# Local attention in order of token groups, its rows loaded eight head pairs at a time, its maxima rows placed by ScalarE's DMAs

## The chip, the cores and the metric

The kernel runs on all 8 cores of one Trainium2 chip. Two cores share one sequence of the batch of 4: each computes the first half of the network for all 2048 tokens and the second half for its own 1024. There is no exchange between cores. The metric is the device time of the slowest core in microseconds; lower is better.

## The reference, cut to what matters

```python
x = x + _L0_attn_a_ref(_layernorm(x), w_qkv, w_proj, b_proj)   # local attention: 16 heads of 16, |key - query| <= 32
x = x + _L0_ffn_ref(_layernorm(x), CB, SCB, bias)              # one 256x256 product
x = x + _L0_attn_b_ref(_layernorm(x), Wq, Wk, Wv, Wo)          # causal attention with positions
x = x + _L0_ffn_ref(_layernorm(x), CB, SCB, bias)
```

In the local attention every query sees the keys at most 32 tokens away: `valid = (|key_pos - query_pos| <= 32)`, then softmax over them, times the values, heads joined, times `w_proj`, plus `b_proj`. x is 4 x 2048 x 256 f32.

## The kernel before

Five stages follow one another, with a barrier between them. `token_phase` "first" (norm, turn, queries, keys and values), `attention_phase` "window" (the local attention), `token_phase` "middle" (output projection, feed-forward, norm, queries, keys and values of the second attention), `attention_phase` "causal", `token_phase` "last". The change touches the first three.

**First stage.** Eight groups of 256 tokens. For each, PE turns the normed tokens and makes two products of 512 columns (queries, keys) and one of values; ACT rounds the products to f16 (`hi`, L666) and DVE makes the remainders (L606) into a buffer of two groups; SP stores both and the values to DRAM (`q_parts`, `k_parts`, `values`; L506, L510). A buffer is free again when the store of two groups earlier has landed. Rows for the attention are loaded back from DRAM by `load_row` (L146, issued at L158) into `query_rows` and `key_rows`: a partition holds one feature of a head, and each half of the 128 partitions ("side") takes every second head, as pairs. Q_RUNS and K_RUNS say that of each side's four loads two write 16 partitions and two write 32. The sequence is cut at 3/8 and 5/8 (PIECES). Of the first four heads (step k = 0), two pieces are loaded in the first stage, the third at the start of the window stage; the other three steps are loaded in halves during it.

**Window attention.** Sixteen groups (k, g): four steps of four heads, and in each four groups of 512 queries. A list of slots is written out for all engines. For group x: its four jobs of maxima (PE L1220 to L1231, DVE reduction L1392) lie in slot x, then POOL splits the maxima into two f16 halves (L1451 to L1455), PE turns them (L1272), ACT copies them (`copy_top`, L1328) and SP writes them as rows beside the queries by two DMAs (`place_tops`, L1059). Scores come in slot x + 4 (LEAD), with ACT's two exponentials (L1342), the product with values one slot later (L1183), and ACT's copy to `o_sb` (L1318). The first and the last group of the sequence ("edges") need an extra mask matmul for each job (L1225). PE's first maxima wait for the rows of piece one; at the start ACT makes the masks (L1288 to L1293) and DVE the largest weight (L171) from which a scale is found.

Two groups make a span: SP sends its row sums to `sums` (L233) and its products to `at` (L242), DVE inverts the sums (L253), SP stores the inverse to DRAM (L261) and loads it back broadcast (L272), and `scale_span` (L285) multiplies, on POOL for the first six of the eight spans, on DVE for the last two, in the middle stage. Both engines run in order and the lag is short: INVERT_LAG is 1 slot, POOL's is 2. SP issues every DMA of the kernel in one order: row loads, values (L1049), maxima rows, sums, products and inverses.

**Middle stage.** PE's projection (L740) of a token group needs all heads of its tokens, so it waits for seven scaled spans, and for all eight from the fifth group of tokens. DVE adds it to X (L555).

## Time and profile before

| | us |
|---|---|
| median of 3 runs | 523.81 (522.38 to 527.35) |
| profiled execution | 523.48 |
| its span, slowest core (core 0) | 521.7 |
| spans of the other cores | 513.5 to 519.2 |
| first stage | 0 to 64.7 |
| window attention, lead (no scores yet) | 64.7 to 88.4 |
| window attention, to the last copy of products | 88.4 to 183.9 |
| to DVE's first addition of the middle stage | 183.9 to 200.6 |
| middle stage from there | 200.6 to 277.2 |
| causal attention and last stage | 277.2 to 521.7 |

The span runs from the first to the last instruction of the slowest core. Times in the views are microseconds from its start. PE is TensorE, DVE VectorE, ACT ScalarE, POOL GpSimd, SPq the queue of SyncE, on which DMA issues are shown. The busy share of DMA is the mean over the core's 16 DMA engines. An engine's busy time doesn't count waits, nor the issuing of DMAs.

### The profile page before, as it was taken

The page shows a single profiled execution, that of the slowest core. Times are in us where ns is not written, and L with a number is a line of the kernel's source. Part 1 is how long each engine was busy: PE and PEld are TensorE (multiplying, and loading weights), DVE is VectorE, ACT ScalarE, POOL GpSimd, SP SyncE. Part 2 cuts the span into 40 slices and gives each one's busy share as a digit, 9 for nine tenths or more (in the row PEclk, how much of TensorE's full clock was granted, in tenths as well). Part 3 has the DMA queues.
Part 4 walks back from the last instruction along what each step waited for, and adds up shares of the span by engine and source line. Part 5 has one row for each costly group of instructions (what it writes and reads, how often), then busy time and mean ns, then how long its engine had stood idle before and what let it go on. Part 6 is the DMA issues. An engine that isn't in the chain of part 4 may idle for free. (4 is left out here: it accounts for less than half of the span.)

```text
span 521.7 us, 14781 instructions; the slowest of 8 cores (513.5 to 521.7 us)
## 1 busy us (share of the span) xinstructions
PE 424.6 (81%) x5802; PEld 256.2 (49%) x5802; DVE 341.3 (65%) x805; ACT 284.2 (54%) x413; POOL 139.2 (27%) x297
## 2 busy tenths in 40 slices
PE   1689666977877506799996999999999999997666
PEld 0689633555545405699992333333334433433245
DVE  3645354343444005999757889999999999874065
ACT  3457441354264703656541245787777787897523
POOL 1322017321232322754300220222521010000156
PEclk9989955598599958999996559999999999999799
DMA  7778758466734242012565202315001110100012
GB/s 214 172 198 191 207 114 182 95 131 160 141 81 83 57 84 63 10 34 82 138 167 150 69 24 64 94 30 147 4 2 25 24 25 1 25 3 18 18 32 72
DMA packets 57181, 44.76 MB, mean 86 GB/s; under 512 B 14104, under 2 KB 51192, under 8 KB 57112
## 3 DMA queue, kind: packets, MB, share of 16 engines
q1 hardware_dynamic: 57112, 43.82, 34.8%
q8 instruction: 46, 0.75, 0.6%
q14 instruction: 23, 0.19, 0.1%
HBM read 26.95 MB, written 13.11 MB: 77 GB/s over the span
## 5 line engine op out<-in xcount | busy, mean ns | idle before, releaser
L1342 ACT ACTIVATE causal_probs<-causal_s_bank 128x1024 f32<-128x1024 f32 (+3 forms) x160 | 138.9, 895 | 42.4 <-PE causal_s_bank L1121 22.5
L1402 DVE TENSOR_REDUCE causal_part<-causal_m_bank 128x1 f32<-128x512 f32 x192 | 118.8, 682 | 9.4 <-PE causal_m_bank L1240 7.9
L1240 PE MATMUL causal_m_bank<-key_rows,query_rows 48*128 48x512 f16 (+1 forms) x320 | 105.9, 395 | 10.0 <-DVE causal_part L1402 4.7
L1121 PE MATMUL causal_s_bank<-query_rows,key_rows 52*128 52x256 f16 (+3 forms) x640 | 98.8, 267 | 0.9 <-DMA query_rows<-causal_top_rows 0.2
L1189 PE MATMUL causal_o_bank<-causal_probs,causal_V 128*17 128x256 f32 (+3 forms) x1280 | 93.3, 366 | 0.7 <-ACT o_sb L1318 0.6
L1398 DVE CUSTOM_DVE_ANT_0 causal_junk<-causal_m_bank,masks 128x256 bf16<-128x256 f32 (+1 forms) x128 | 63.7, 552 | 6.8 <-PE causal_m_bank L1240 6.3
L1392 DVE TENSOR_REDUCE window_part<-window_m_bank 128x4 f32<-128x512 f32 x64 | 41.0, 683 | 38.2 <-PE window_m_bank L1231 38.2
L1121 PEld LDWEIGHTS causal_s_bank<-query_rows,key_rows 52*128 52x128 f16 x640 | 36.7, 96 | 56.2 <-issue 27.4
L1240 PEld LDWEIGHTS causal_m_bank<-key_rows,query_rows 48*128 48x128 f16 x320 | 27.6, 95 | 42.1 <-DVE causal_part L1402 23.2
L285 POOL TENSOR_TENSOR at<-at,inv 64x1024 f32<-64x1024 f32 (+1 forms) x12 | 21.7, 1806 | 95.9 <-DMA inv<-attn_inv 95.9
L1220 PE MATMUL window_m_bank<-window_mask_m,window_eyes 64*128 64x512 bf16 x64 | 24.1, 494 | 18.3 <-DVE window_part L1392 14.5
L1342 ACT ACTIVATE window_probs<-window_s_bank 128x1024 f32<-128x1024 f32 x32 | 31.9, 1014 | 12.7 <-PE window_s_bank L1158 12.7
L1451 POOL TENSOR_SCALAR causal_neg<-causal_top 128x8 f32<-128x8 f32 x16 | 3.8, 238 | 127.0 <-DVE causal_top L1410 126.6
L1189 PEld LDWEIGHTS causal_o_bank<-causal_probs,causal_V 128*17 128x17 f32 x1280 | 21.8, 96 | 31.3 <-issue 21.1
L776 PE MATMUL first_qk_bank<-first_xT_q,qkv_a 128*128 128x256 f32 x192 | 29.5, 310 | 6.0 <-DVE first_xT_q L589 6.0
L1328 ACT ACTIVATE window_top_rows<-window_m_bank 8x512 f16<-8x512 f32 x16 | 9.4, 586 | 44.8 <-PE window_m_bank L1272 44.8
L1125 PE MATMUL causal_s_bank<-ident_b,causal_mask_k 64*128 64x64 bf16 x256 | 31.9, 199 | 0.0
L776 PEld LDWEIGHTS first_qk_bank<-first_xT_q,qkv_a 128*128 128x128 f32 x192 | 27.2, 215 | 6.6 <-DVE first_xT_q L589 6.6
L740 PE MATMUL middle_y_bank<-proj_a,at 128*128 128x256 f32 x64 | 16.8, 413 | 13.9 <-DVE at L285 13.7
L253 DVE RECIPROCAL sums<-sums 128x32 f32<-128x32 f32 (+1 forms) x16 | 4.8, 300 | 34.3 <-DMA sums<-o_sb 34.0
L606 DVE SCALAR_TENSOR_TENSOR first_parts<-first_qk_bank,fit,first_parts 128x512 f16<-128x512 f32 x16 | 12.0, 751 | 21.9 <-ACT first_parts L666 21.9
L1183 PE MATMUL window_o_bank<-window_probs,window_V 128*17 128x64 f32 x1024 | 21.1, 242 | 4.7 <-ACT o_sb L1318 4.0
(160 smaller groups left out, 722.4 us busy)
## 6 DMA issues: line engine op xcount, KB each, us to landing
window_V<-values SPq DMA_DIRECT2D x16, 272.0 KB, 5.4
values<-first_v_rows SPq DMA_DIRECT2D x8, 272.0 KB, 5.3
values<-middle_v_rows SPq DMA_DIRECT2D x8, 272.0 KB, 3.1
causal_V<-values SPq DMA_DIRECT2D x8, 272.0 KB, 4.5
X<-in_x SPq DMA_DIRECT2D x8, 256.0 KB, 8.3
q_parts<-first_parts SPq DMA_DIRECT2D x8, 256.0 KB, 5.1
k_parts<-first_parts SPq DMA_DIRECT2D x8, 256.0 KB, 5.0
at<-o_sb SPq DMA_DIRECT2D x32, 64.0 KB, 3.3
```

The costliest lines, as they stand in the source:

```text
L285: engine.tensor_tensor(at, at, w["inv"][base:base + HG * D, x % 2, 0:cols.stop - cols.start], ALU.mult).then_inc(w["scaled"], 1)
L776: last = pe.matmul(bank, w[w_qkv][:, w_half, c, i * P:(i + 1) * P], x[:, g % 2, x_half, c, :], start=(p == 0 and not middle), stop=(p == l ...
L1121: last = pe.matmul(bank[:, off:GW], KA[rows, at, PAD + kb * P:PAD + (kb + 1) * P], QA[rows, at, PAD + g * GW + off:PAD + (g + 1) * GW], st ...
L1125: last = pe.matmul(bank[:, off:off + KSTEP], mask_k[all_rows, :], w["ident_b"][all_rows, all_rows], start=False, stop=True)
L1183: last = pe.matmul(o_bank[32 * i:32 * i + VW, n * WQ:(n + 1) * WQ], V[:, g * (GW // WQ) + n, k * HG + i, :], probs[:, n_pv % PROBS, j, n * ...
L1189: last = pe.matmul(o_bank[32 * i:32 * i + VW, off:GW], V[:, kb, k * HG + i, :], probs[:, n_pv % PROBS, j, off:GW], start=first, stop=(u == ...
L1220: pe.matmul(bank[:], eyes[rows, 0:P // WQ].rearrange("p n q -> p (n q)"), mask_m[rows, 1].unsqueeze(1).broadcast_to([SIDE, TG, P]), start= ...
L1240: last = pe.matmul(bank_of("job", i + a)[:, h * n:(h + 1) * n], QA[rows, at + h, PAD + t * P:PAD + (t + 1) * P], KA[rows, at + h, PAD + c ...
L1342: act.activation(probs[:, u % PROBS, HE * half:HE * (half + 1), off:GW], s_bank[:, n_half % 2, :, off:GW], ACT.Exp, scale=exp_scale).then_ ...
L1392: ins = dve.tensor_reduce(part[:, j, t:t + TG, 0], bank[:].rearrange("p (a k) -> p a k", k=P), AX, ALU.max)
L1398: ins = dve.tensor_tensor_reduce(junk[:, n_job % 2, h * n:(h + 1) * n], bank[:, h * n:(h + 1) * n], mask_q[:, BANK - n:BANK], 1.0, LOWEST, ...
L1402: ins = dve.tensor_reduce(part[:, j, t, c:c + 1], bank[:, 0:n], AX, ALU.max)
```

## The change

The window attention goes through its groups in the order (g, k): all sixteen heads of 512 tokens, then the next 512. To that end:

- Queries and keys are stored in DRAM as (feature, side, q, o, half, token), with the weights' columns regrouped in five conversions in place of three, and `load_block` loads 16 partitions, all eight pairs and one piece of the tokens at a time: 12 loads a piece, 36 in all. Piece one is loaded in the first stage with groups 2 to 6, piece two at the start of the window stage, piece three in slots 2 to 5, three loads a slot. Values are loaded once per g for all heads.
- A span is one token group and eight heads. The weights of both projections are placed by rows to match (six loads in place of two, LATE = 11).
- Maxima rows are placed by two DMAs that ACT issues right behind its copy.
- INVERT_LAG is 3 slots, POOL's 4. POOL scales four spans, DVE the other four in the middle stage at its projections 1, 2, 4 and 5; SP loads the inverses of the last two at its steps 2 and 3. The projection of a token group waits for the two spans of its tokens.
- Masks are made by POOL and the largest weight by DVE in the first stage; PE's two small matmuls for it move behind the first maxima.

```diff
+QUERY_PARTS, KEY_PARTS = (0, 0, 1), (0, 1, 0)
+BLOCK_LOADS = SIDES * (len(QUERY_PARTS) + len(KEY_PARTS))
...
-LATE = 7
+LATE = 11
...
+def load_block(queue, w, parts, piece, i, arrived):
+
+
+    side, i = divmod(i, BLOCK_LOADS // SIDES)
+    which, i = divmod(i, len(QUERY_PARTS))
+    dst, src, part = w["rows"][which], parts[which], (QUERY_PARTS, KEY_PARTS)[which][i]
+    row = side * SIDE + D * i
+    first, last = (x * src.shape[-1] // 8 for x in piece)
+    queue.dma_start(dst[row:row + D, :, PAD + first:PAD + last],
+                    src[:, side, :, :, part, first:last].rearrange("d q o t -> d (q o) t")).then_inc(arrived, 16)
...
-    windows = x < WINDOW_SPANS
-    width = SPAN_WIDTHS[not windows]
-    k, first = divmod((x if windows else x - WINDOW_SPANS) * width, S if windows else OWN)
-    if not windows:
+    if x < WINDOW_SPANS:
+        g, half = divmod(x, 2)
+        rows, chunks = slice(half * HG * D, (half + 1) * HG * D), slice(0, KC)
+        cols, inverse = slice(g * BANK, (g + 1) * BANK), w["inverse"][0][x]
+    else:
+        width, n = SPAN_WIDTHS[1], x - WINDOW_SPANS
+        k, first = divmod(n * width, OWN)
         first = CAUSAL_ORDER[k][first // width * 2] // 2 * width
-    heads, cols = slice(k * HG, (k + 1) * HG), slice(first, first + width)
-    return k % 2 * HG * D, heads, cols, w["inverse"][not windows][heads, cols]
+        rows, chunks = slice(k // 2 * HG * D, (k // 2 + 1) * HG * D), slice(k % 2, k % 2 + 1)
+        cols, inverse = slice(first, first + width), w["inverse"][1][n]
+    return w["at"][rows, chunks, cols], inverse, rows
...
-        sp.dma_start(w["at"][base + j * D:base + (j + 1) * D, heads.start // (2 * HG), cols],
-                     w["o_sb"][32 * j:32 * j + D, i, 0:n]).then_inc(w["raw_in"][i], 16)
+        sp.dma_start(at[j * D:(j + 1) * D], w["o_sb"][32 * j:32 * j + D, i, 0:n].rearrange(
+            "p (c n) -> p c n", c=at.shape[1])).then_inc(w["raw_in"][i], 16)
...
+    def placed_a(to, x):
+        x = x.rearrange("(j a k r) n -> a j r k n", j=PAIRS, a=2, k=KC)
+        rows = SIDES * D
+        return [(to[(a * PAIRS + j) * rows:(a * PAIRS + j + 1) * rows], x[a, j]) for a in range(2)
+                for j in range(PAIRS)]
...
+    mask_q, mask_f = mask_views(w, True)
+    pool.wait_ge(w["masks_in"], 16 * 2)
+    for to, x in ((w["mask_k"], mask_f), (w["mask_m"], mask_q)):
+        pool.tensor_copy(to[:].rearrange("p a k -> p (a k)"), x).then_inc(w["window_masks"], 1)
+    for side in range(SIDES):
+        rows = slice(side * SIDE, (side + 1) * SIDE)
+        pool.wait_ge(w["window_masks"], 2 + side)
+        pool.tensor_copy(w["eyes"][rows], w["ident"][rows, rows].unsqueeze(1).broadcast_to([SIDE, BANK // WQ, WQ])
+                         ).then_inc(w["window_masks"], 1)
...
+    SCALED_WITH = (1, 2, 4, 5)
...
+    if first_phase:
+        LOADED_WITH = [range(LOADED_WITH[0].start, NGR - 1)]
...
+                if last_phase:
                     load_inverse(sp, w, spans_done - 1)
...
+                    if middle and t in (2, 3):
+                        load_inverse(sp, w, spans_done - 4 + t)
...
-                if middle:
-                    scale_span(dve, w, spans_done - 2)
...
-                        if middle and stage == "project" and g == NGR // 2 - 1:
-                            scale_span(dve, w, spans_done - 1)
+                        if middle and stage == "project" and g in SCALED_WITH:
+                            scale_span(dve, w, spans_done - len(SCALED_WITH) + SCALED_WITH.index(g))
...
+                        if first_phase and g == NGR - 1:
+                            dve.wait_ge(w["late_in"], 16 * LATE)
+                            largest_of(dve, w, late_weights(w)[0], 1)
...
-                            pe.wait_ge(w["scaled"], spans_done - 1 + (g >= NGR // 2))
+                            pe.wait_ge(w["scaled"], g // 2 * 2 + 2 if middle else spans_done - 1 + (g >= NGR // 2))
...
-    groups = [(k, g) for k in range(STEPS) for g in (range(QG) if windows else CAUSAL_ORDER[k])]
+    groups = ([(k, g) for g in range(QG) for k in range(STEPS)] if windows else
+              [(k, g) for k in range(STEPS) for g in CAUSAL_ORDER[k]])
...
-    INVERT_LAG = 1 if windows else 4
-    FROM, EACH, AHEAD = (1, 4, 2) if windows else (4, 1, 8)
+    INVERT_LAG = 3 if windows else 4
+    FROM, EACH, AHEAD = (2, 3, 2) if windows else (4, 1, 8)
...
+        def inverted_in(n):
+
+            return [x // 2 for x in copied_in(n) if x % 2 and x < GROUPS - 1]
...
+        def place_tops(queue, x):
+
+
+            k, g = groups[x]
+            queue.wait_ge(top_copied, x + 1)
+            for side in range(SIDES):
+                first = side * SIDE + TERM_ROWS
+                rows = top_rows[side * SIDE_TOPS:(side + 1) * SIDE_TOPS, x % 2]
+                queue.dma_start(QA[first:first + SIDE_TOPS, k * PAIRS:(k + 1) * PAIRS,
+                                   PAD + g * GW:PAD + (g + 1) * GW],
+                                rows.unsqueeze(1).broadcast_to([SIDE_TOPS, PAIRS, GW])
+                                ).then_inc(tops_in[x % 2], 16)
...
+                later = ([(0, 0, i) for i in range(BLOCK_LOADS)] * 2 if windows else
+                         [(k, half, i) for k in range(1, STEPS) for half in range(2) for i in range(ROW_LOADS)])
...
-                    for x in placed_in(n):
-                        place_tops(x)
-                    if 0 < n + 1 < QG + 0:
+                    if not windows and u is not None and 0 <= u - (U - 2) < QG:
+                        load_v(u - (U - 2), late=1)
+                    for x in placed_in(n) if not windows else ():
+                        place_tops(sp, x)
+                    if windows and n % QG == 1 and n // QG < QG:
+                        load_v(n // QG)
+                    if not windows and n + 1 < QG:
...
+                    if windows:
+                        for x in inverted_in(n - INVERT_LAG):
+                            store_inverse(sp, w, x)
+                        for x in inverted_in(n - INVERT_LAG - 1):
+                            if x < GROUPS // 2 - 2:
+                                load_inverse(sp, w, x)
...
-                if windows:
-                    turn_largest(pe, w, fit_bank, 1)
-                    share_largest(pe, w, fit_bank, 1)
...
                         if windows and x == HG - SIDES:
+                            turn_largest(pe, w, fit_bank, 1)
+                        if windows and x == 2 * HG - SIDES:
+                            share_largest(pe, w, fit_bank, 1)
                             turn_cb()
...
+                        if windows:
+                            place_tops(act, n)
...
-                if windows:
-                    dve.wait_ge(w["late_in"], 16 * LATE)
-                    largest_of(dve, w, full, 1)
-                    keep_largest(dve, w, fit_bank, 1)
-                    find_fit(dve, w, fit_bank, 1, C ** -0.5)
...
+                    for n in inverted_in(slot - INVERT_LAG):
+                        invert_sums(dve, w, SPAN0 + n)
+                    if windows and slot == 0:
+                        keep_largest(dve, w, fit_bank, 1)
+                    if windows and slot == 1:
+                        find_fit(dve, w, fit_bank, 1, C ** -0.5)
...
-                todo += [(copied_at(min(2 * x + 3, GROUPS - 1)) + 2, 1, x) for x in range(GROUPS // 2 - 2)]
+                todo += [(copied_at(min(2 * x + 3, GROUPS - 1)) + (INVERT_LAG + 1 if windows else 2), 1, x)
+                         for x in range(GROUPS // 2 - (4 if windows else 2))]
...
-        k, q, q_own = parts("k_parts", S), parts("q_parts", S), parts("q_own_parts", OWN)
+        k, q_own = parts("k_parts", S), parts("q_own_parts", OWN)
+        sided_k, sided_q = (nc.dram_tensor(n, (D, SIDES, H // 4, 2, HALVES, S), F16, kind="Internal").ap()
+                            for n in ("sided_k_parts", "sided_q_parts"))
```

## Rows read from the trace of the kernel before

**Rows 1.** Stretches: us, busy us (instructions) by engine, PE clock, DMA share, GB/s.
```profile
0.00:64.70 64.70, 43.99 (x323) 42.88 (x323) 30.98 (x73) 32.15 (x54) 13.69 (x40) 0.97 0.76 195
88.40:183.90 95.50, 73.30 (x2141) 48.74 (x2140) 34.86 (x59) 46.91 (x62) 26.91 (x49) 0.82 0.54 110
200.60:277.20 76.60, 68.72 (x537) 65.40 (x536) 59.63 (x129) 41.54 (x76) 32.05 (x72) 1.00 0.31 85
```

**Rows 2.** Waits between 88.4 and 184 us: total us, times, longest.
```profile
POOL at L285 <- DMA inv<-attn_inv: 35.9, 5, 10.3
DVE sums L253 <- DMA sums<-o_sb: 30.7, 6, 8.6
```

**Rows 3.** Timeline of a quiet window slot: start, duration, instruction [idle before <-releaser].
```profile
149.69 0.59 ACT L1328 ACTIVATE window_top_rows<-window_m_bank 8x512 f16<-8x512 f32 x1 [1.77 <-PE window_m_bank L1272]
150.19 0.57 ACT L1318 ACTIVATE o_sb<-window_o_bank 128x512 f32<-128x512 f32 x1
150.67 1.90 ACT L1342 ACTIVATE window_probs<-window_s_bank 128x1024 f32<-128x1024 f32 x2
...
153.20 1.34 SPq L1059 DMA_DIRECT2D query_rows<-window_top_rows  x2
...
154.07 0.59 ACT L1328 ACTIVATE window_top_rows<-window_m_bank 8x512 f16<-8x512 f32 x1 [1.50 <-PE window_m_bank L1272]
```

**Rows 4.** Timeline of the window attention's lead and first slots.
```profile
67.84 0.58 PE L1220 MATMUL window_m_bank<-window_mask_m,window_eyes 64*128 64x512 bf16 x1
...
78.41 0.61 PE L1220 MATMUL window_m_bank<-window_mask_m,window_eyes 64*128 64x512 bf16 x2 [0.96 <-DVE window_part L1392]
...
83.13 0.58 PE L1220 MATMUL window_m_bank<-window_mask_m,window_eyes 64*128 64x512 bf16 x1 [0.96 <-DVE window_part L1392]
...
88.43 0.61 PE L1152 MATMUL window_s_bank<-window_eyes,window_mask_k 64*128 64x64 bf16 x4
...
90.53 2.11 SPq L158 DMA_DIRECT2D query_rows<-q_parts  x2
...
102.89 0.61 PE L1152 MATMUL window_s_bank<-window_eyes,window_mask_k 64*128 64x512 bf16 x2
```

**Rows 5.** Timeline of the window attention's end and the middle stage's start.
```profile
172.45 0.56 SPq L233 DMA_DIRECT2D sums<-o_sb  x1
...
174.43 0.35 DVE L253 RECIPROCAL sums<-sums 128x32 f32<-128x32 f32 x1 [8.55 <-DMA sums<-o_sb]
...
183.25 0.60 ACT L1318 ACTIVATE o_sb<-window_o_bank 128x512 f32<-128x512 f32 x1 [1.30 <-PE window_o_bank L1183]
...
188.85 0.58 SPq L272 DMA_DIRECT2D inv<-attn_inv  x1
...
191.29 0.56 SPq L233 DMA_DIRECT2D sums<-o_sb  x1
...
195.64 1.22 DVE L285 TENSOR_TENSOR at<-at,inv 64x1024 f32<-64x1024 f32 x1 [4.21 <-DMA inv<-attn_inv]
...
200.59 0.69 DVE L555 TENSOR_TENSOR X<-middle_y_bank,X 128x512 f32<-128x512 f32 x1 [2.21 <-PE middle_y_bank L740]
```

**Rows 6.** Stretches with stores alone (61 to 64) and row loads alone (92 to 94).
```profile
61.00:64.00 3.00, 0.24 (x3) 0.04 (x1) 0.32 (x1) 0.60 (x1) 0.00 (x0) 0.96 1.02 303
...
92.00:94.00 2.00, 2.00 (x39) 1.23 (x38) 0.88 (x2) 0.00 (x0) 0.00 (x0) 0.50 1.01 156
```

**Rows 7.** DMA issues between 290 and 300 us: KB each, median us to landing.
```profile
key_rows<-k_parts SPq DMA_DIRECT2D x2, 128.0 KB, 2.5
key_rows<-k_parts SPq DMA_DIRECT2D x2, 64.0 KB, 2.5
```

**Rows 8.** Timeline of the first stage: its first row loads, ACT's last-but-one query conversion.
```profile
40.07 0.81 SPq L158 DMA_DIRECT2D query_rows<-q_parts  x2
...
58.40 0.69 ACT L666 ACTIVATE first_parts<-first_qk_bank,fit 128x512 f16<-128x512 f32 x1 [0.84 <-PE first_qk_bank L776]
```

160 lines of the change are left out of this document (83 added, 77 removed).

## Prediction, before the changed kernel was run

> **What bounds the kernel now.** I read the table of stretches first [rows 1]. The core's span is 521.7 us. The token stage before the window attention takes 64.7 us, with the DMA engines busy 76% of it. The window attention runs until 183.9, the middle token stage until about 277, and after that the change touches nothing, so only the first 277 us matter. Between 88.4 and 183.9 no engine is full: PE 73.3 of 95.5 us, ACT 46.9, DVE 34.9, DMA 0.54. That is a stage made of waits, and the list of waits says which [rows 2]: POOL stands 35.9 us for the inverse sums to come back from DRAM before it can scale (its next splitting of maxima is queued behind), and DVE stands 30.7 us for the row sums before a reciprocal (its next maxima are queued behind). Both are in-order engines that wait in the middle of a slot for a DMA issued only one slot earlier.
>
> A quiet slot shows what the stage could be [rows 3]: ACT's copy of the maxima rows starts at 149.69 and the next one at 154.07, so 4.38 us a slot at full clock. ACT in it: 0.59 + 0.57 + 1.90 = 3.06 us. SP's two placements take 1.34 us. While PE still has its half clock (0.50 until past 100) a slot is PE's: the scores of the first slot start at 88.43 and those of the fourth at 102.89, 14.5 us for three [rows 4]. From 102.89 to the last copy's end at 183.85 it takes 81.0 us for 12 slots with a turn of maxima and 4 without, where 4.4 us apiece would be some 60.
>
> At the seam [rows 5] the last copy ends at 183.85, the next stage starts at 191.29, DVE stands 4.21 us for an inverse before it scales span 6 (195.64; the first projection waits for that), and DVE's first addition to X is at 200.59: 16.7 us after the last copy.
>
> **The change, part by part**, against the profiled execution's own 523.48 us (span 521.7; the median of the runs shown is 523.81, so the two can be taken as one).
>
> *1. Row loads, ahead of the attention.* Heads leave the first stage in another order, so that one load carries 16 partitions times all eight pairs. The bytes stay: 6.29 MB. Before, 5/8 of the first four heads' rows (0.98 MB) were moved during the first stage; now it is 3/8 of all (2.36 MB in 12 loads of 196,608 B), and the first maxima need all 12. What is a load worth? In a backlog of row loads the engines were full (1.01) at 156 GB/s, in a backlog of stores full (1.02) at 303 [rows 6]. And a load of 64 KB landed in 2.5 us like one of 128 KB [rows 7]: by K_RUNS the first writes 16 partitions and the second 32. So time goes with the bytes per partition row, not with the bytes. In the mix of before two thirds of the bytes went to 32 partitions; if 16 have half the rate of 32, 156 GB/s gives 16 alone 156 x 2/3 = 104 GB/s. All new loads have 16. One costs 196,608 / 104 = 1.9 us, all 12 cost 22.7 us (before: 0.98 MB / 156 = 6.3 us). Bounds: 7.8 us at the stores' 303, 15.1 at 156. I take 104, which fits both rows.
>
> The row shows the mixed backlog at 156 GB/s. The Trainium skill (SBUF — State Buffer, Door 1: The DMA port swizzle) says that sixteen neighbouring partitions reach 4 of SBUF's 16 DMA ports of some 27.2 GB/s each. By that page, as an estimate, the 12 loads would take 21.7 us; by the row's 156 unchanged, 15.1. It speaks against loads of 16 partitions, and the landings of [rows 7] agree with it.
>
> Stores of a token group are 803 KB, 2.65 us at 303 GB/s. The queue, first come first served, from the first load at about 40.6 [rows 8]: two loads to 44.4, stores 47.0, two loads 50.8, stores 53.5, three loads 59.2, stores 61.8, two loads 65.6, stores 68.3, three loads 74.0. The fifth group's stores land 3 us after ACT's conversion of 58.40 wants their buffer; that lies under the same wait. With 1.5 us for landing and about 0.5 for the smaller late-weight loads and five conversions in place of three, the first maxima start at 76.0 and not at 67.84 [rows 4]: **+8.2 us**. The 3 us that masks, weights' maxima and the fit take ahead of the first maxima today (64.7 to 67.84) move to POOL's and DVE's idle time in the first stage; here they gain nothing, since the loads come last. If the loads were fast, they would be 2.5 us.
>
> *2. Order by token group.* All four of the first groups now lie at the edge of the sequence and have an extra mask matmul each. Two plain pairs of maxima and a turn took 78.41 to 83.13 = 4.72 us; two edge pairs and a turn, up to scores that wait for no bank, 83.13 to 88.43 = 5.30 us [rows 4]. With that bank wait it would be about 6.2. Two more such slots in the lead: **+3.0 us** (1.2 to 3). The lead is 23.6 us, first scores at 99.6. The same edges are taken off later slots, where PE isn't what ends a slot.
>
> *3. Loads during the attention.* Second piece: 12 x 131,072 B / 104 = 15.1 us, from about 78 to 93.5; it is wanted at about 100. Values 1.11 MB at 303: 3.7, to 97; wanted one slot after the first scores. Third piece 22.7 and more values 3.7: to 123.6, landed 125. Group 8's maxima want it at 99.6 + 14.5 + 4.95 + 1 = 120: **+5 us** (0 to 8).
>
> *4. Maxima rows placed by ACT; lags.* ACT's slot becomes 3.06 + 1.34 + its wait for its own copy and gaps, some 0.5: 4.9 to 4.95 us, more than the 4.38 of today's quiet slot, so ACT bounds the slot. No row shows an issue by ACT. Bounds for the two: nothing, and 2.11 us, what two loads cost SP under backlog [rows 4]; I take SP's 1.34 for the same form. The inverse now has three slots (14.8 us) to DVE and two more for POOL; landings of sums (172.45 to 174.43, at most some 5 us) and the 6.8 us of an inverse load (188.85 issue, 195.64 use) lie inside them [rows 5]. Fewer spans are left to POOL (4, not 6). So slots 7 to 15 take 9 x 4.95 = 44.5, plus the 5 of part 3; slot 16 with its last turn 4.95; two slots with exponentials and copy alone 3.2 each; the last unit to its copy 4.9: together 65.8 in place of 81.0, **-15.2 us** with those 5 us in it. The last copy ends at 76.0 + 23.6 + 14.5 + 65.8 = 179.9, 4.0 us earlier.
>
> *5. Seam.* Today POOL's wait for the last inverse ends the stage 7.4 us after the last copy. Now it is SP, which after the 14th copy sends span 6 (some 3 us), stores span 5's inverse, waits for that to land (2 to 4 us by the landing of the sums) and stores span 6's: 2 to 5 us after the last copy with the barrier, I take 4.0: **-3.4 us**. Projections of the first tokens need spans 0 to 3 only, scaled long since; DVE is then bound by the last sums (issue 0.6, landing 2.0 [rows 5], reciprocal 0.35, memset 0.96): first addition 4.4 us after the start and not 9.3: **-4.9 us**.
>
> *6. Middle stage.* DVE scales four spans inside its loop where it was one: 3 x 1.22 = 3.7 us. DVE is busy 59.6 of 76.6 us there, PE 68.7 [rows 1]; early groups hide a part: **+2.5 us** (0 to 3.7). SP's two loads of inverses go out at its steps 2 and 3, two groups ahead of use.
>
> Sum: -4.0 - 3.4 - 4.9 + 2.5 = -9.8: 523.5 - 9.8 = 513.7, **514 us**.
>
> **Rivals.** *A: the loads aren't slow.* If they run at 156 to 303 GB/s, the first maxima come at 66 to 70 and part 3's wait is gone: some 11 us better, 503. For: single landings are mostly fixed time. Against: [rows 6, 7].
>
> *B: the loads cost the whole gain.* Backlog until 125 also delays values, sums and products, and the late conversions pull at the first stage. At 80 GB/s the 12 loads take 29.5 us, 7 more, and the third piece another 7: 514 + 8 (part of it overlaps) = 522, no change. For: the busy share of 0.76 already; the landings' slope over bytes is steep. Against: 156 GB/s was measured full.
>
> *C, the other side: ScalarE's issue.* A placement holds the in-order ACT, with exponentials and output copies behind it, and PE waits for both. Decides from +1.1 us a slot (9.8 / 9 slots). If backlog holds ACT as it held SP, or twice as long, the pair costs 3.4 us instead of 1.34: 9 x 2.0 = 18 more, 532 us. For: 2.11 us at 90.53 is such a hold. Against: that queue was its own and full; ACT's carries 8 KB pieces only, and after 125 there is no backlog.
>
> **How the numbers follow.** Chances: forecast 0.48 (507 to 519), A 0.21, B 0.20, C 0.11. The time is that of the likeliest. The range takes A with a quiet slot of 4.4 us and B fully, and a little of C: 501 to 527. About 1% (5 us) is what a measurement can tell from no change; below 518.6 lie A and nearly all of the forecast: 0.66; within 1%: B and a rest, 0.24; slower: 0.10.
>
> **What would show it.** Part 1: the window stage's first maxima at 74 to 78, ended by a wait for a load of query or key rows, DMA share near 1.0 from 45 on at 100 to 200 GB/s; at 68 or less part 1 is wrong. Part 3: a PE wait for rows of about 5 us near 120. Part 4: copies of maxima rows 4.9 us apart, no wait for sums on DVE or for inverses on POOL, and between the copy and the next output copy some 1.4 us of ACT issuing. Part 5: first addition 8 to 9 us after the last copy. Part 6: middle stage 2 to 3 us longer from its first addition on. The prediction is wrong above all if 16-partition loads have another rate than 104 GB/s.

## The result and the profile after

The changed kernel takes 531.73 us (median of 4 runs, 530.42 to 534.71), the kernel before in the same session 525.58: a ratio of 1.0113, 95% interval [1.0075, 1.0151]. That is 1.1% slower, where 514 us had been forecast and 501 to 527 as the range. Ratios, here and below, leave out executions in the chip's slower state, mostly such in which the cores of one die ran at a lower granted clock; medians do not. The profiled execution took 531.22 us; its slowest core is core 1 with 529.3 us, the others 517.5 to 528.7.

A single core is a poor yardstick here, so the next table has means over the eight cores of each profiled execution, read from their timelines: when the first maxima start, and then how many us pass to each next milestone. "Copy" is ACT's copy of a group's products to `o_sb` (its start; for the last one, its end). "Gaps" are PE's idle times of 1.5 us or more between 66 and 185 us that the timeline puts down to issue (no semaphore), in us a core. The other rows belong to the experiments.

| kernel | first maxima | to first scores | to copy 1 | to copy 4 | to copy 12 | to last copy | to next stage | to first addition | to causal attention | gaps |
|---|---|---|---|---|---|---|---|---|---|---|
| before | 67.0 | 20.6 | 13.9 | 17.4 | 46.7 | 13.2 | 7.0 | 8.7 | 77.1 | 2.4 |
| after | 69.0 | 24.6 | 19.7 | 14.2 | 46.7 | 10.5 | 8.6 | 6.6 | 79.1 | 7.2 |
| before_act | 66.7 | 20.6 | 14.7 | 16.2 | 48.0 | 12.0 | 7.1 | 9.5 | 77.1 | 3.0 |
| paced | 66.8 | 24.6 | 12.8 | 18.4 | 48.5 | 10.6 | 9.2 | 6.6 | 79.1 | 8.6 |
| tops_sp | 67.5 | 24.6 | 11.6 | 18.7 | 44.7 | 12.5 | 8.8 | 7.3 | 78.9 | 8.2 |
| vspread | 68.7 | 24.6 | 12.8 | 17.1 | 46.2 | 11.2 | 8.7 | 7.5 | 78.8 | 3.3 |
| rows32 | 66.8 | 24.8 | 16.1 | 13.4 | 46.4 | 10.4 | 8.8 | 7.4 | 78.9 | 7.1 |
| lag1 | 70.1 | 24.6 | 19.8 | 14.2 | 51.3 | 10.6 | 4.0 | 7.2 | 79.1 | 7.4 |
| seam | 69.1 | 24.6 | 19.4 | 14.0 | 46.9 | 10.8 | 3.9 | 3.8 | 79.1 | 7.2 |
| seam_lag1 | 67.4 | 24.6 | 19.5 | 14.2 | 50.3 | 10.7 | 0.9 | 3.1 | 79.2 | 7.2 |
| all4 | 68.2 | 24.6 | 12.5 | 15.7 | 46.5 | 11.4 | 3.0 | 3.3 | 79.5 | 2.8 |
| all4_sp | 67.5 | 24.6 | 11.9 | 16.8 | 44.0 | 14.6 | 1.7 | 3.7 | 79.1 | 4.2 |
| all4_sp_lag1 | 68.8 | 24.6 | 12.2 | 16.5 | 47.3 | 16.2 | 0.9 | 3.2 | 78.9 | 4.6 |
| no_edges | 66.9 | 18.6 | 17.1 | 19.8 | 47.0 | 11.1 | 8.5 | 7.1 | 79.1 | 10.8 |
| before_copy | 67.5 | 20.6 | 13.1 | 16.8 | 48.6 | 14.7 | 7.1 | 9.0 | 77.3 | 1.7 |
| before_copy4 | 66.9 | 20.6 | 13.2 | 16.3 | 63.5 | 18.2 | 6.8 | 9.5 | 77.4 | 9.0 |

Before and after differ by +2.0 at the first maxima, +4.0 in the lead, +5.8 to the first copy, -3.2, 0.0 and -2.7 to the last, +1.6 and -2.1 at the seam, +2.0 in the middle stage: 7.3 us later at the causal attention. What follows is not longer than before: the mean span grew by 6.4 us (517.3 to 523.7). The same stretches as in [rows 1], now on core 1 (columns: us, busy us and instructions of PE, PEld, DVE, ACT, POOL; PE clock, DMA share, GB/s):

```profile
0.00:65.19 65.19, 44.58 (x323) 43.47 (x323) 32.31 (x76) 31.46 (x54) 15.26 (x44) 0.95 0.85 198
94.83:187.89 93.06, 70.50 (x2133) 47.93 (x2132) 34.65 (x58) 46.73 (x62) 22.11 (x47) 0.79 0.49 91
203.97:283.09 79.12, 69.06 (x528) 66.09 (x529) 63.02 (x133) 42.19 (x77) 33.74 (x72) 0.96 0.31 85
```

PE has the same work as before, at a mean clock of 0.79 where it was 0.82. The waits of core 1 between 94 and 188 us, which answer to [rows 2] (us in total, times, longest):

```profile
POOL at L301 <- DMA inv<-attn_inv: 18.5, 3, 8.5
DVE sums L269 <- DMA sums<-o_sb: 13.6, 2, 10.1
PE window_o_bank L1272 <- issue: 6.9, 3, 3.4
ACT window_top_rows L1409 <- DMA query_rows<-window_top_rows: 3.7, 1, 3.7
PE window_s_bank L1239 <- DMA query_rows<-window_top_rows: 3.1, 1, 3.1
PE window_m_bank L1320 <- issue: 2.5, 1, 2.5
PE window_s_bank L1239 <- issue: 2.4, 1, 2.4
```

The old two waits are shorter. On the mean of the eight cores, from the first scores to the last copy, POOL's fell from 32.1 to 21.4 us and DVE's from 26.7 to 11.8. New are a wait of PE and ACT for maxima rows (PE's is 3.0 to 3.5 us on every core), and PE standing 11.8 us on nothing but issue. Where the first comes from shows in SP's and ACT's timeline (start, us, instruction, count):

```profile
72.43 1.24 SPq L156 DMA_DIRECT2D query_rows<-sided_q_parts  x3
...
81.09 3.22 SPq L156 DMA_DIRECT2D key_rows<-sided_k_parts  x3
...
88.55 8.44 SPq L156 DMA_DIRECT2D key_rows<-sided_k_parts  x3
```

```profile
89.13 1.33 ACTq L1099 DMA_DIRECT2D query_rows<-window_top_rows  x2
...
95.55 1.33 ACTq L1099 DMA_DIRECT2D query_rows<-window_top_rows  x2
96.94 2.14 ACT L1425 ACTIVATE window_probs<-window_s_bank 128x1024 f32<-128x1024 f32 x2 [1.42 <-issue]
102.78 0.59 ACT L1409 ACTIVATE window_top_rows<-window_m_bank 8x512 f16<-8x512 f32 x1 [3.70 <-DMA query_rows<-window_top_rows]
```

SP issues all 24 row loads of the second and third piece and four of values in one go. Its code still says three loads a slot, but what held it back was its wait for the copied maxima rows ahead of placing them, in each slot; that wait went to ACT with the placements. The burst keeps the DMA engines at 1.1 until 104 to 114, depending on the core, 128 KB to 544 KB at a time, and the second group's maxima rows, issued at 89.13, reach PE at 102.74. The queues of this core tell where that time goes. From 91 to 99 us ACT's queue (q10) moves nothing, from 99 to 102 its 24 packets of this placement (packets, MB, share):

```profile
q1 hardware_dynamic: 739, 1.00, 110.7%
```

```profile
q1 hardware_dynamic: 277, 0.37, 103.7%
q10 hardware_dynamic: 24, 0.02, 5.4%
```

The first of them starts at 99.6, 10.5 us after the issue, and the last ends at 101.3.

### The profile page after: what moved, and what is told of

The parts are those of the page before. It is cut to its first block and busy times, and to the rows that moved or that the text cites. A ratio compares the mean times of both kernels' runs of the same rounds, so it can differ in the third digit from the quotient of the medians.

```text
span 529.3 us, 14724 instructions; the slowest of 8 cores (517.5 to 529.3 us)
## 1 busy us (share of the span) xinstructions
PE 430.0 (81%) x5802; PEld 259.8 (49%) x5802; DVE 343.3 (65%) x809; ACT 282.2 (53%) x411; POOL 137.9 (26%) x299
## 5 line engine op out<-in xcount | busy, mean ns | idle before, releaser
L1278 PE MATMUL causal_o_bank<-causal_probs,causal_V 128*17 128x256 f32 (+3 forms) x1280 | 94.8, 371 | 0.5 <-ACT o_sb L1399 0.4
L301 POOL TENSOR_TENSOR at<-at,inv 64x512 f32<-64x512 f32 (+1 forms) x10 | 17.0, 1696 | 83.0 <-DMA inv<-attn_inv 83.0
L1309 PE MATMUL window_m_bank<-mask_m,eyes 64*128 64x512 bf16 x64 | 23.5, 483 | 12.2 <-DVE window_part L1470 7.2
L1272 PE MATMUL window_o_bank<-window_probs,window_V 128*17 128x64 f32 x1024 | 21.5, 241 | 10.6 <-issue 6.9
L804 PE MATMUL middle_y_bank<-proj_a,at 128*128 128x256 f32 x64 | 18.9, 451 | 9.4 <-PEq L144 9.4
## 6 DMA issues: line engine op xcount, KB each, us to landing
window_V<-values SPq DMA_DIRECT2D x8, 544.0 KB, 10.4
key_rows<-sided_k_parts SPq DMA_DIRECT2D x12, 192.0 KB, 11.4
```

Source lines behind the costliest of these rows:

```text
L804: last = pe.matmul(bank, at_tile(c, tokens_at(g) * TG + x), w[w_proj][:, c, :], start=(c == 0), stop=(c == KC - 1))
L1272: last = pe.matmul(o_bank[32 * i:32 * i + VW, n * WQ:(n + 1) * WQ], V[:, g * (GW // WQ) + n, i // SIDES * (H // PAIRS) + k * SIDES + i % S ...
L1278: last = pe.matmul(o_bank[32 * i:32 * i + VW, off:GW], V[:, kb, k * HG + i, :], probs[:, n_pv % PROBS, j, off:GW], start=first, stop=(u == ...
L1309: pe.matmul(bank[:], eyes[rows, 0:P // WQ].rearrange("p n q -> p (n q)"), mask_m[rows, 1].unsqueeze(1).broadcast_to([SIDE, TG, P]), start= ...
```

## The experiments

Ratios are to the kernel before, with 95% intervals. Diffs are against the changed kernel unless told otherwise.

**Placement and pacing.** `paced`:

```diff
-                    for x in placed_in(n) if not windows else ():
-                        place_tops(sp, x)
+                    for x in placed_in(n):
+                        if windows:
+                            sp.wait_ge(top_copied, x + 1)
+                        else:
+                            place_tops(sp, x)
```

> The changed kernel, with one wait more: in the window attention SyncE waits, slot by slot, until the maxima rows of that slot's group have been copied, as it had to when it placed them itself; ScalarE still places them. Nothing is left out. Theory (a transfer backlog that the move of the placements set free): in the changed kernel SyncE issues all 24 row loads of the second and third piece and two loads of values in one go between 72 and 97 us, and the second unit's scores wait 3.1 us for maxima rows issued at 89.1 that land near 102.7. With the wait the third piece goes out one slot at a time; the placement then lands within about 4 us of its issue, the wait of 3.1 us on PE and 3.7 us on ScalarE is gone, first scores to first output copy shrink from 19.65 us (mean of the cores) to 14 to 16, and the time falls by 3 to 6 us to some 526 to 529, level with the kernel before. Rival (ScalarE's own queue is slow whatever SyncE does): the placements still land 10 us or more after issue and the time stays at 531 to 533. Second rival (the loads of the third piece were merely moved): PE waits instead for rows of the third piece at group 8's maxima, 3 to 6 us near 125, and nothing is gained.

1.0118 [1.0056, 1.0179]. The wait for maxima rows is gone (12.8 us to the first copy in place of 19.7), and a row load of 192 KB lands faster. DMA issues of core 1 from 70 to 112 us, of after and then of this kernel (KB each, median us to landing):

```profile
query_rows<-sided_q_parts SPq DMA_DIRECT2D x6, 192.0 KB, 15.5
key_rows<-sided_k_parts SPq DMA_DIRECT2D x6, 192.0 KB, 17.6
```

```profile
query_rows<-sided_q_parts SPq DMA_DIRECT2D x6, 192.0 KB, 5.1
key_rows<-sided_k_parts SPq DMA_DIRECT2D x6, 192.0 KB, 6.6
```

But the total did not fall: 4.2 us came back in the next three slots and 1.8 in the eight behind them. No wait for the third piece took their place, as the second rival had it. PE's gaps on issue did, with 8.6 us a core. One from core 4's timeline, which shows no idle engine that PE could be waiting for:

```profile
160.67 0.40 PE L1275 MATMUL window_o_bank<-window_probs,window_V 128*17 128x64 f32 x11
...
166.36 1.58 PE L1275 MATMUL window_o_bank<-window_probs,window_V 128*17 128x64 f32 x51 [5.29 <-issue]
```

A run of 64 equal matmuls breaks off after 11 of them. The same core by stretches (columns as above):

```profile
160.00:164.00 4.00, 1.07 (x30) 0.58 (x29) 1.55 (x3) 1.45 (x2) 0.00 (x0) 1.00 1.12 187
164.00:168.00 4.00, 1.64 (x57) 1.62 (x57) 0.00 (x0) 0.00 (x0) 3.32 (x6) 0.52 0.55 119
```

Two loads of values (1.09 MB) had been issued at 154.6 and the products of a span at 160.3; the DMA engines were full at 160 to 164. Behind the gap the granted clock is at half (1.2 GHz), so a gap costs more than its length; in the changed kernel 17 of 22 such gaps have a mean granted clock under 0.6 in the 2 us behind them.

`tops_sp` gives the placements back to SP (ACT's call of `place_tops` out, SP's `if not windows` out).

> The changed kernel with the placement of the maxima rows given back to SyncE (undoes that one part). Nothing is left out. Theory (backlog): SyncE is paced again by its wait for the copied rows, so the burst of loads is gone and first scores to first output copy shrink from 19.65 us to about 14 to 16; the steady slots, whose inverses now come three slots later, stay at 4.3 us, since SyncE no longer waits for inverses in the middle of a slot; time 526 to 529. Rival (ScalarE's issue is what costs, 1.33 us a pair in each of the 16 slots): besides the lead the slots from the fourth to the twelfth copy shrink too, from 46.7 us by 5 or more, and the time is 520 to 524, clearly under the paced kernel. If neither, the lead and the slots stay and the time is 531.

1.0017 [0.9984, 1.0049]. The first copy as in `paced`, and copies 4 to 12 in 44.7 us in place of 48.5: as the rival had it in part. Who issues matters too, in this pair: 1% less time, and the two intervals do not touch.

`before_act` is the kernel before with ACT issuing the two placements behind its copy; SP keeps its wait.

> The kernel before, with one part of the change alone: ScalarE issues the two placements of the maxima rows right behind its copy, SyncE keeps only the wait for that copy, so that its loads go out as they did. Nothing is left out. Theory: ScalarE's issue costs 1.33 us of ScalarE a slot, and a quiet slot grows from 4.38 us by 0 to 0.3 (ScalarE has 3.06 us of work in it), while SyncE is free 1.35 us earlier for loads and sends; the time stays within 1% of before (521 to 528), and the placements land within 3 to 4 us since there is no burst. Rival (ScalarE's issue is dear, 1.1 us a slot or more, as my third rival in the prediction had it): the slots from the fourth to the twelfth copy grow from 46.7 us to 54 or more, and the time is 533 or more.

0.9976 [0.9946, 1.0006]; copies 4 to 12 took 48.0 us in place of 46.7. With the two comparisons that differ in nothing else (`paced` to `tops_sp`, `all4` to `all4_sp`) ACT's issuing costs 1.3, 3.8 and 2.5 us in eight slots, 0.2 to 0.5 us a slot, by one profiled execution of each. In the kernel before, the total did not rise with it. The dear issue of 1.1 us a slot does not exist, and a quiet slot of the changed kernel shows it:

```profile
123.89 0.57 ACT L1409 ACTIVATE window_top_rows<-window_m_bank 8x512 f16<-8x512 f32 x1
124.49 1.33 ACTq L1099 DMA_DIRECT2D query_rows<-window_top_rows  x2
125.87 0.60 ACT L1399 ACTIVATE o_sb<-window_o_bank 128x512 f32<-128x512 f32 x1 [1.41 <-issue]
126.36 1.94 ACT L1425 ACTIVATE window_probs<-window_s_bank 128x1024 f32<-128x1024 f32 x2
128.17 0.57 ACT L1409 ACTIVATE window_top_rows<-window_m_bank 8x512 f16<-8x512 f32 x1
```

4.28 us from copy to copy, ACT without a pause: not the 4.95 of the prediction, and not more than the 4.38 of [rows 3].

**Do TensorE's instructions wait for the DMA engines?** Both kernels' profiles list a DMA queue that no line of the kernel issues on, with 46 transfers; over 5,802 matmuls and 5,802 weight loads its 0.75 MB are 65 B for each:

```profile
q8 instruction: 46, 0.75, 0.6%
```

So a transfer of 16 KB brings some 126 matmuls with their weight loads, and a slot has some 145. `before_copy` and `before_copy4` add useless transfers to the kernel before, one and four:

```diff
+                    if windows and n == 13:
+                        for i in range(4):
+                            sp.dma_start(w["copy_to"][i], scr["v"][0:1024]).then_inc(copied_sem, 16)
```

> The kernel before, with one useless transfer added: in slot 13 of the window attention (about 150 us, a quiet slot) SyncE issues a copy of 1024 rows of the values tensor (1.11 MB in pieces of 1,088 B, as a load of values has them) from DRAM to a spare DRAM tensor; nothing waits for it but SyncE at the stage's end. Theory (TensorE's own instructions come by DMA and wait behind a burst): the page of the changed kernel shows a queue of kind instruction with 46 transfers of 16 KB, as much as its 11,600 matmuls and weight loads at 64 B; so while the copy keeps the engines full, TensorE stands 2 to 6 us in the middle of a run of matmuls, idle time put down to issue, not to a semaphore; the granted clock is at half for some 8 us after it, and the sums or inverses issued in that stretch land 3 us or more late; copies 4 to 12 take 46.7 us plus 4 to 9, and the time grows by 4 to 8 us. Rival (TensorE's gaps have another cause): only sums and inverses are late; no gap put down to issue at 150 to 160, and the time stays within 1 to 2 us of before.

1.0002 [0.9963, 1.0042]: nothing, as the rival had it. Two cores have a gap 6 to 7 us behind the copy (1.8 and 2.2 us), and the gaps sum to 1.7 us a core. But the dose was small: the share reaches 1.00 to 1.23 in 2 us and no more than 0.89 to 0.94 in 4 us. (`copied_sem` is waited for by SP at the stage's end.) The next expectation puts it at 0.6 to 0.8 for some 6 us, which is too low. So the dose was raised:

> The kernel before with the useless DRAM-to-DRAM copy of 1.11 MB issued four times in a row in slot 13 of the window attention (4.5 MB read and written; one of them kept the engines only 0.6 to 0.8 busy for some 6 us and moved nothing). Theory (TensorE's instructions wait behind a burst when it fills the engines): the DMA share is at 0.9 or more for 15 us or longer, and in that stretch TensorE stands, with nothing it waits for but issue, one to three times for 2 to 6 us, 5 us or more in all on each core, where the kernel before has 2.4 us of such gaps a core over the whole stage; the time grows by 8 us or more, sums and inverses being late too. Rival (such gaps have another cause): the sums of gaps put down to issue stay at 2 to 3 us a core, and only waits for sums, inverses and maxima rows grow.

1.0358 [1.0286, 1.0430], 18 us. Not all of it is gaps: copies 4 to 12 take 63.5 us in place of 46.7, and in them PE's idle time on issue grew from 2.7 to 10.8 us and its wait for maxima rows from 0.3 to 6.8. Each of the eight cores now has a gap of 3.7 us or more behind the copies' issue, 9.0 us a core in all against 2.4. Core 4's timeline and stretches:

```profile
157.04 3.27 SPq L1086 DMA_DIRECT2D copy_to<-values  x4
```

```profile
162.35 0.41 PE L1237 MATMUL window_m_bank<-key_rows,query_rows 48*64 48x128 f16 x14
173.22 0.32 PE L1237 MATMUL window_m_bank<-key_rows,query_rows 48*64 48x128 f16 x2 [10.46 <-issue]
```

```profile
162.00:166.00 4.00, 0.76 (x17) 0.34 (x16) 0.01 (x1) 0.34 (x1) 0.88 (x4) 0.89 0.93 148
166.00:170.00 4.00, 0.00 (x0) 0.00 (x0) 0.00 (x0) 0.00 (x0) 0.00 (x0) 0.50 1.06 174
```

After 14 of 16 equal matmuls, whose operands all lie in SBUF and whose bank was granted at the first of them, PE stands for 10.5 us, and the other engines soon with it. The DMA queues of this core from 162.7 to 173.3 us, that is in the gap (packets, MB, share):

```profile
q1 hardware_dynamic: 77, 1.81, 94.9%
q8 instruction: 1, 0.02, 1.2%
```

One transfer of instructions, beside a queue that fills the engines. When it was moved can be read from the same queues: none from 162.8 to 170.2, one from 170.2 to 172.4.

```profile
q1 hardware_dynamic: 48, 1.11, 91.7%
```

```profile
q1 hardware_dynamic: 11, 0.38, 89.6%
q8 instruction: 1, 0.02, 5.6%
```

It starts at 170.32 and ends at 172.29, and PE goes on at 173.22. The kept traces show the same nearly everywhere. In the sixteen profiled executions of this case PE has 279 gaps of 1.5 us or more, put down to issue, ahead of a matmul that waits for no semaphore, between 66 and 185 us. In 273 of them the end of a q8 transfer lies inside, and PE goes on 0.9 to 2.0 us after it (median 1.5); in the other six it ended 0.3 us or less before the gap. In the changed kernel it is 22 of 22, 1.2 to 1.9 us after. Before each of those 22, PE had started 252 to 483 matmuls and weight loads since the previous transfer's end, about one to two transfers' worth. Chance would not put a transfer's end at the same distance each time. The copies go from DRAM to DRAM and nothing waits for them, so neither a semaphore nor a place in SBUF is what PE stands for. What is left, and fits the times, is the next block of its own instructions.

The Trainium skill (Runtime: NRT & Kernel Launch, Instruction fetch mechanics) fits: an engine's instructions come in blocks of 16 KiB over a DMA queue that its sequencer drives. It calls the cost of a block mostly hidden. Most are hidden in the changed kernel too (22 gaps on eight cores, beside 46 transfers a core in the whole run), but one behind the four copies cost 10.5 us.

`vspread` is `paced` with the values in 16 loads, one a slot:

```diff
...
-                    if windows and n % QG == 1 and n // QG < QG:
-                        load_v(n // QG)
+                    if windows and n < QG * QG:
+                        load_v_part(n)
...
```

> The changed kernel with SyncE paced by the copied maxima rows (as in the earlier run), and the values loaded in 16 loads of 272 KB, one a slot, in place of 8 loads of 544 KB, two together in every fourth slot. Same bytes, nothing left out. Theory (bursts hold TensorE's instructions, sums and inverses): in the paced kernel two value loads issued at 154.6 keep the DMA share at 1.1 until 164; the inverse issued at 153.9 comes at 164.0, the sums issued at 159.7 at 168.2, and TensorE stands 5.3 us in a run of 64 matmuls from 161 to 166 with no semaphore to wait for, then runs at half clock. With the loads spread no stretch of 4 us after 125 has a DMA share over 0.9, gaps of over 2 us put down to issue are gone, POOL's longest wait for an inverse falls from 11.0 to under 6, copies 4 to 12 fall from 48.5 us to 42 to 45, and the time is 3 to 6 us under the paced kernel: 524 to 528. Rival (the gaps come from the edges and the order of the slots): copies 4 to 12 stay at 47 to 49 and the time at 529 to 532.

1.0013 [0.9973, 1.0054]. Gaps 3.3 us a core in place of 8.6, first scores to last copy 87.3 us in place of 90.3. No stretch of 4 us after 126 has a share over 0.79 on any core; copies 4 to 12 take 46.2 us, less gained than the 42 to 45 expected. Two things are in the way. Six gaps of 1.6 to 2.1 us remain between 127 and 142, with shares of 0.28 to 0.55 in them, each ended by a q8 transfer like the others; so full engines are not needed for a short gap. And PE's wait for POOL's halves of the maxima, 0.1 us in the eight slots before, is now 2.5 us, with POOL standing for inverses. Against `paced` it is 1% with the same bytes; the intervals just miss each other.

**The rows.** `rows32` puts the halves outermost in DRAM, and loads a run of halves as 32 partitions:

```diff
...
-    row = side * SIDE + D * i
+    part, n = runs[i]
+    row = side * SIDE + D * sum(n for _, n in runs[:i])
-    queue.dma_start(dst[row:row + D, :, PAD + first:PAD + last],
-                    src[:, side, :, :, part, first:last].rearrange("d q o t -> d (q o) t")).then_inc(arrived, 16)
+    queue.dma_start(dst[row:row + n * D, :, PAD + first:PAD + last],
+                    src[part:part + n, :, side, :, :, first:last].rearrange("p d q o t -> (p d) (q o) t")
+                    ).then_inc(arrived, 16)
...
```

> The changed kernel with the two fp16 halves outermost in the scratch tensor, so that neighbouring halves can be loaded as 32 partitions: 8 row loads a piece in place of 12 (four of 32 partitions, four of 16), the same bytes, and the same groups and slots (2 loads a slot in place of 3). Nothing is left out. Theory (time of a load goes with the bytes of one partition row, 16 partitions being slow): the 8 loads take two thirds of the time of the 12, so DMA share between 40 and 60 us falls from 0.92 to 1.10 to about 0.8, the first stage ends 2 to 3 us earlier (mean 63.3 to about 61), the first maxima come 2 to 4 us earlier, and the backlog after 74 us runs at 155 to 200 GB/s and ends 6 to 10 us earlier, which also takes 2 to 4 us off the wait for maxima rows: 523 to 528 in all. Rival (the bytes cost, not the partitions: 2.36 MB instead of 0.98 MB ahead of the first maxima): GB/s and share stay where they are and the time stays at 530 to 533. Second rival: the store, now with 2-row pieces in three dimensions, gets slower and eats the gain.

1.0052 [1.0020, 1.0084], 0.6% better than the changed kernel, with intervals that overlap slightly. In the burst, over the eight cores and in stretches of 2 us with full engines and under 200 GB/s (so without values), the median is 129 GB/s with rows of 16 partitions alone, and 151 with this mix. As an estimate, if two thirds of the mix's bytes go to 32 partitions, those alone would have 165 GB/s: 16 partitions are slower, but by a fifth and not by the half that the prediction took. The DMA share in the first stage did not fall as expected (about 1.0 to 1.1 from 48 to 64 us in both). The first maxima can't be priced from one execution: in the eight executions of kernels with the changed first stage they start at 66.8 to 70.1, mean 68.2; in four of the old at 66.7 to 67.5, mean 67.0. So the 12 loads cost about 1.2 us, not much against that scatter, and `rows32` with three others of its kind (67.8) gets less than half of that back. What it gains shows behind the burst: 16.1 us to the first copy in place of 19.7.

**The lead.** `no_edges` leaves the lower edge's masks out (`if g in (0, QG - 1)` becomes `if g == QG - 1`, and so for the scores).

> The changed kernel without the masks of the lower edge: in the four groups of the first tokens the one extra mask product per bank of maxima and per bank of scores is left out (so the first 64 queries' scores reach into the padding). Theory (the lead grew by 4.05 us, from 20.59 to 24.64 us between first maxima and first scores, because all four of its groups are edge groups; the prediction said 3.0): the lead falls to 20.5 to 21.3 us and the clock rises no earlier. Rival (half of the growth is the splitting of maxima or other work now in the lead): it falls to 22 to 23.5. The time follows by no more than the difference.

1.0020 [0.9981, 1.0059]. The lead falls by 6.1 us to 18.6, further than expected, as all four of its groups lose their masks and the kernel before has two edge groups in its lead, the first and the fourth. PE's first two pairs of jobs on core 1, of after and then of this kernel:

```profile
70.19 0.60 PE L1309 MATMUL window_m_bank<-mask_m,eyes 64*128 64x512 bf16 x1 [5.00 <-DMA key_rows<-sided_k_parts]
...
73.11 0.60 PE L1309 MATMUL window_m_bank<-mask_m,eyes 64*128 64x512 bf16 x1 [0.87 <-DVE window_part L1470]
```

```profile
70.25 0.61 PE L1309 MATMUL window_m_bank<-mask_m,eyes 64*128 64x512 bf16 x2 [5.64 <-DMA key_rows<-sided_k_parts]
...
72.30 0.61 PE L1309 MATMUL window_m_bank<-mask_m,eyes 64*128 64x512 bf16 x2 [0.87 <-DVE window_part L1470]
```

A pair takes 2.92 us with edge masks and 2.05 without: 1.7 us a group of two pairs. Four groups would give 7.0; `no_edges` gives 6.1, as PE now waits 0.8 us for maxima rows ahead of its first scores. Two more edge groups cost 3.5 of the 4.0 us that the lead grew by. The small matmuls for the scale, which the change moved into the lead (L207, 0.58 us), are about the rest. The burst stands closer to the scores in this kernel, and its gaps are the longest of any but `before_copy4`: between 89 and 108 us every core has one or two of 2.7 to 5.4 us, 10.8 us a core in all, with shares of 1.08 to 1.15 in them. So part of what the masks give is lost again.

**The lags and the seam.** `lag1` sets `INVERT_LAG` to 1.

> The changed kernel with VectorE taking each reciprocal one slot after its sums were issued and not three, and GpSimd scaling two slots later again (undoes the longer lags alone; SyncE follows VectorE's order). Nothing is left out. Theory (the lags do pay, and hide in the total): VectorE waits for sums and GpSimd for inverses inside the slots again, 20 us or more and 30 us or more in sum, copies 4 to 12 take 49 to 53 us in place of 46.7, and the time rises by 3 to 6 us to 534 to 538. Rival (the lags buy nothing here, since a burst makes a transfer later than even three slots): 46 to 48 us and 530 to 533.

1.0056 [1.0016, 1.0097], 531.01 us: not told apart from the changed kernel, whose interval it overlaps. The slots do take 4.5 us more, so the lag works there; and the seam is 4.6 us shorter. The changed kernel's seam on core 1, SP and then DVE:

```profile
188.14 0.57 SPq L288 DMA_DIRECT2D inv<-attn_inv  x1
188.75 0.47 SPq L277 DMA_DIRECT2D attn_inv<-sums  x1
194.52 0.57 SPq L288 DMA_DIRECT2D inv<-attn_inv  x1
195.13 0.47 SPq L277 DMA_DIRECT2D attn_inv<-sums  x1
196.57 0.57 SPq L250 DMA_DIRECT2D sums<-o_sb  x1
```

```profile
188.30 0.35 DVE L269 RECIPROCAL sums<-sums 128x32 f32<-128x32 f32 x1 [7.80 <-DMA sums<-o_sb]
196.65 0.06 DVE L596 MEMSET middle_power<- 128x2 f32 x1 [7.99 <-PEq L144]
202.56 0.35 DVE L269 RECIPROCAL sums<-sums 128x32 f32<-128x32 f32 x1 [5.85 <-DMA sums<-o_sb]
...
203.97 0.63 DVE L614 TENSOR_TENSOR X<-middle_y_bank,X 128x512 f32<-128x512 f32 x1
```

What is made three slots late is still to be made when the last copy is done (187.89): span 5's inverse is stored at 188.75 and SP stands until 194.52 for it to land, only to load it, then stores span 6's; and in the next stage DVE stands 5.85 us for the last sums, issued at 196.57, with its first addition queued behind. On the eight cores the last sums take 4.6 to 6.0 us from issue to the reciprocal. `seam` takes both off the path:

```diff
...
+                if middle:
+                    load_inverse(sp, w, spans_done - 3)
+                    for x in (2, 1):
+                        store_inverse(sp, w, spans_done - x)
...
+                        if middle and stage == "project" and not g:
+                            for x in (2, 1):
+                                invert_sums(dve, w, spans_done - x)
...
-            return [x // 2 for x in copied_in(n) if x % 2 and x < GROUPS - 1]
+            return [x // 2 for x in copied_in(n) if x % 2 and x < GROUPS - (3 if windows else 1)]
...
-                            if x < GROUPS // 2 - 2:
+                            if x < GROUPS // 2 - 3:
                                 load_inverse(sp, w, x)
```

> The changed kernel with its seam eased: the inverses of spans 6 and 7 are made by VectorE behind its first addition in the middle stage and stored by SyncE there, and the inverse of span 5 is loaded there too; so SyncE ends the window stage without waiting for a store to land. Nothing is left out. Theory (part 5 of the prediction was mis-sized because SyncE waits 5.8 us for span 5's inverse to land and VectorE 6 us for the last sums ahead of its first addition): the next stage starts 3 to 5 us after the last output copy in place of 8.6, the first addition comes 3 to 5 us behind that in place of 6.6, of which the middle stage gives 1 to 3 back through later scaling; time 5 us less, 525 to 528. Rival (another engine ends the stage or the scaling is late next): the gain at the seam is under 2 us, or the middle stage takes as much longer.

0.9968 [0.9935, 1.0002], 524.29 us: 1.4% under the changed kernel. Last copy to first addition takes 7.7 us in place of 15.2, and the middle stage gives nothing back. On core 1:

```profile
187.84 0.56 SPq L288 DMA_DIRECT2D inv<-attn_inv  x1
188.45 0.47 SPq L277 DMA_DIRECT2D attn_inv<-sums  x1
```

> The changed kernel with the eased seam (as in the earlier run) and the reciprocals back at one slot after the sums. Nothing is left out. With the seam as it was, the short lag cost 4.5 us between the fourth and the twelfth copy (51.25 in place of 46.71 us) and gave 4.6 us back at the seam (4.0 in place of 8.6 us), so the time stood still. Theory (the long lags pay in the slots and lose the same at the seam only because SyncE must wait there for late inverses): with the seam eased both lags leave 4 us or less between last copy and next stage, and the short lag now costs its 4 to 5 us in full, 528 to 530 against 524. Rival (the slots' loss is worth nothing by itself): same time as with the eased seam alone, 523 to 525.

0.9958 [0.9920, 0.9996], 523.20 us: the same as `seam`. My theory fell. The slots lose 3.5 us and the seam gives 3.7 back even with the waits gone, since with one slot of lag almost nothing is left to do behind the last copy (0.9 us to the next stage).

**Together.** `all4` joins `rows32`, the pacing, `vspread` and `seam`; in `all4_sp` SP places the maxima rows; `all4_sp_lag1` has the lag at 1.

> The changed kernel with four things mended together: 8 row loads a piece with up to 32 partitions, SyncE paced by the copied maxima rows, values in 16 loads of 272 KB one a slot, and the eased seam. Nothing is left out. Theory: the first stage ends 2 us earlier, first scores to first copy take 12 to 13 us in place of 19.65, the gaps put down to issue fall from 7.2 us a core to 2 to 4, seam and first addition gain 7 us, while the faster first copies leave slots 5 to 8 one to three us longer; by the single runs (seam -7.6 us, rows -3, spread values about -2) the time is 515 to 520 us, 1.2 to 2% under the kernel before. Rival (the parts relieve the same waits and do not add up): 521 to 524.

> The same four mended, but with SyncE placing the maxima rows, as in the kernel before. Nothing is left out. Theory: ScalarE's 1.33 us of issuing a slot is on the path of the slots (with SyncE placing, copies 4 to 12 took 44.7 us and with ScalarE, paced, 48.5), so this is 1 to 4 us faster than the version with ScalarE placing: 512 to 518. Rival (SyncE's placements now stand behind its sends and loads, 3 to 4 us of issuing in a slot, and the next scores wait for them): slower than the version with ScalarE placing by 1 to 3 us, and TensorE shows waits for maxima rows.

> The fastest version so far (four things mended, SyncE placing the maxima rows), with the reciprocals one slot after the sums instead of three. Nothing is left out. With the eased seam alone the short lag cost 3.5 us between the fourth and the twelfth copy and gave 3.7 us back between the last copy and the first addition. Theory (the lags only move where the same chain of sums and inverses is waited for): again no difference, 514 to 518, with the slots 2 to 4 us longer and the seam shorter by as much. Rival (with values spread the transfers land within one slot, so the short lag no longer costs anything in the slots): 1 to 3 us faster, 512 to 515. Second rival (the long lag pays once the bursts are gone): 518 to 521.

| kernel | median us | ratio to before |
|---|---|---|
| all4 | 518.25 | 0.9856 [0.9807, 0.9905] |
| all4_sp | 516.07 | 0.9822 [0.9774, 0.9869] |
| all4_sp_lag1 | 515.93 | 0.9819 [0.9779, 0.9859] |

All three beat both kernels, by 1.4 to 1.8% and 2.5 to 2.9%. The intervals of `all4` and `all4_sp` overlap. A third time the lag does not change the time: copies 4 to 12 take 47.3 us in place of 44.0, last copy to first addition 4.1 in place of 5.4. These are from the slowest of the six executions of `all4_sp_lag1` (520.95 us, beside 515.36 for the one of `all4_sp`), so where the rest comes back is not shown.

## Why the prediction was wrong

The step that failed is Part 4's "slots 7 to 15 take 9 x 4.95". The forecast gain of 15.2 us lay in it, and the slots gained nothing: copies 4 to 12 take 46.7 us, 5.8 a slot, as before. The seam (Part 5) was mis-sized by 7.8 us on top of it, while Part 1 had forecast a delay about 7 us longer than the one that came.

- **Part 1, first maxima: +8.2 us predicted, about 1.2 measured** (2.0 in the two profiles). The mechanism was right: PE waits for key rows on every core (3.8 to 7.3 us) and the share is over 1.0. Mis-sized was the rate, 104 GB/s, worked out from one row of mixed loads and a halving taken from the landings of [rows 7]; alone such loads ran at 129. And loads and stores were added up one after another, some 190 GB/s in all from 40.6 to 74.0, while the engines moved 249 GB/s with both at once (mean of eight cores, 48 to 64 us). The Trainium skill (SBUF — State Buffer, Door 1: The DMA port swizzle), by which the prediction estimated 21.7 us for the 12 loads, that is 109 GB/s for 16 partitions, has the order of size; the runs show 129, with several such loads under way at once.
- **Part 2, edges: +3.0 predicted, +4.0 measured**, of which 3.5 are the two more edge groups, as `no_edges` and the timelines show, and the rest is about the small matmuls that the prediction had left out.
- **Part 3, a 5 us wait for the third piece near 120:** it did not come. The backlog was over between 104 and 114 and its price was paid elsewhere: 3.0 to 3.5 us of waiting for maxima rows on every core, and with what followed 5.8 us to the first copy, of which 3.2 came back by the fourth.
  The prediction had put SP's loads into slots, and had not asked what paces SP once its only wait in those slots is moved; the removed wait was the throttle.
- **Part 4, -15.2 us for the slots: the main failure, in the step "slots 7 to 15 take 9 x 4.95".** From first scores to last copy 80.3 us were predicted; 91.0 passed, as in the kernel before (91.2). The quiet slot was even better than forecast (4.28), but the mean over copies 4 to 12 is 46.7 / 8 = 5.8 us in both kernels.
  I had taken all the time above a quiet slot for waits on sums and inverses. Those waits did shrink, and others took their place. PE's idle time in these eight slots (mean of eight cores, idle times over 0.15 us) was 4.3 us for DVE's maxima, 1.3 for POOL's halves, 2.7 on issue and 0.2 for ACT's copy; now it is 1.1, 0.1, 5.7 and 1.4. The large part on issue is gaps without a semaphore, 7.2 us a core from 66 to 185 us where it was 2.4, in the burst and behind the two later pairs of value loads (now 1.09 MB at once, where a pair was 544 KB).
  The gaps in these slots are 4.1 us of it, and the half clock behind them costs about as much again: the eight slots take 4.4, 4.3, 6.7, 7.4, 6.1, 5.1, 7.9 and 4.9 us, with gaps in the third and the seventh, and in the fourth and fifth PE is busy for 7.1 of 7.4 and 5.8 of 6.1 us at a mean granted clock of 0.75 and 0.89.
  That gaps are the whole of it is not shown: with their sum down to 3.3 and 2.8 us (`vspread`, `all4`) the eight slots still take 46.2 and 46.5 us, PE's wait for POOL having come back.
  Also, this stretch was read from core 0 alone, where first scores to last copy took 95.4 us, while the mean was 91.2. And the reading "12 slots with a turn of maxima and 4 without" from 102.89 on does not fit the prediction's own later sum, which counts 13 slots there.
- **Part 5, the seam: -8.3 us predicted, -0.5 measured.** "SP stores span 5's inverse, waits for that to land (2 to 4 us)" was the right step with the wrong size, 5.8 us; and the last sums, issued behind an inverse's load and store at the very start of DVE's wait, landed 4.6 to 6.0 us after their issue and not 2.0. Why landings here take that long is open. With the step taken out (`seam`) the predicted gain appears: -8.0.
- **Part 6, middle stage: +2.5 predicted, +2.0 measured.** This step held.
- **Rivals.** The time is C's (532), which is luck, as the mechanism is not: ScalarE's issuing costs 0.2 to 0.5 us a slot and not 2.0. B named the real agent, a backlog that delays other transfers, but looked for it in the rows' own rate.

## What to carry to other kernels

When a wait is moved to another engine, look at what it was pacing where it stood: SyncE's loads became a burst. (Pacing them again did not shorten this kernel by itself; with the values spread as well it did.) Count a large transfer's cost at everything that shares the DMA engines, the instructions of TensorE among them; splitting 1.09 MB into 272 KB a slot was worth 1% here. A lag hides a wait in the slots and shows again at the stage's end, so move the last links of the chain into the next stage before lengthening it.

## What was not expected of the hardware

- TensorE stands in the middle of equal matmuls while useless copies fill the DMA engines, up to 10.5 us (`before_copy4`). Each such gap ends 0.9 to 2.0 us after a 16 KB transfer on the instruction queue. One copy, which fills the engines for some 2 us, costs nothing measurable (`before_copy`), yet gaps of 1.6 to 2.1 us occur at shares of 0.28 to 0.55 too (`vspread`).
- An 8 KB placement on ScalarE's own queue took over 12 us to land while SyncE's queue was in a burst, and held nobody with the loads paced. The Trainium skill (DMA: Bandwidth & Descriptors, Queues, rings and completion order) says that an engine takes turns, packet by packet, between the queues for which it has work; by that a small transfer should pass a backlog quickly. The trace agrees from the first packet on: the 24 take 1.7 us between the burst's. The 10.5 us pass before the first of them starts, and what holds it there is not shown.
- SyncE's issue of three loads grew from 1.24 to 8.44 us behind the backlog.
